# Layer 1's first projection: the bias by a fused eviction on VectorE and an addition on GpSimd, dis applied by ScalarE

### What does this kernel compute?

```python
h = layer_norm(x, gamma1, beta1)
h = h @ Wm1 + bm1                       # 256 -> 512
h = gcn_conv(h, edge_index, W1, b1)     # out[dst] += (h @ W1)[src] * dis[src] * dis[dst], then + b1
h = gelu(h)
y = gcn_conv(h, edge_index, W2, b2)
```

### What does the change do?

The call of `project` for "l1p" becomes a block of its own, unrolled over the 25 tiles. TensorE first spreads the two bias rows over 125 partitions, and ScalarE keeps them in SBUF. Per tile the two bias columns are no longer scaled, transposed, copied or multiplied. VectorE evicts with `row0 * degree + PSUM`, GpSimd adds `row1`, ScalarE applies Gelu and then dis, each in place. The buffers and the order of TensorE's transposes and products stay. (Besides, three semaphores of `project` are not allocated where the norm's statistics were computed before.)

```diff
-        project("l1p", acc1, 2, w11, H, None,
-                lambda t, o: nc.scalar.activation(at(acc, t, 0, H), o, ACT.Gelu), on_scalar=True,
-                aug=b11_r, scale=dis1, store=(table2, acc, H),
-                touch=lambda t: nc.vector.tensor_scalar(at(acc, t, 0, H), at(acc, t, 0, H), col(dis1, t), None, ALU.mult))
+        def grow():
...
+            row0, row1 = flat[:, 2 * H:3 * H], flat[:, 3 * H:4 * H]
+            degree = small[0:P, 5, :]
+            with nc.Block() as block:
+                @block.tensor
+                def _(pe):
+                    for k in range(2):
+                        nc.tensor.matmul(bank[6 + k][0:P, :], ident[0:2, k:k + 1].broadcast_to([2, P]), b11_r[0:2, :],
+                                         start=True, stop=True).then_inc(spread, 1)
+                    def turn(t):
+                        pe.wait_ge(ready, t + (base + 1))
+                        wait_if(pe, copied, t + (base - 1))
...  two transposes
+                    def multiply(t):
+                        pe.wait_ge(copied, t + (base + 1))
+                        wait_if(pe, finished, t + (base - 1))
...  two products with w11
+                    for t in range(TILES + 1):
+                        if t < TILES:
+                            turn(t)
+                        if t:
+                            multiply(t - 1)
+                @block.vector
+                def _(dve):
+                    nc.vector.tensor_tensor(degree, acc1[0:P, :, D], dis1, ALU.mult).then_inc(weighted, 1)
+                    dve.wait_ge(weighted, 1)
...  feed: tile_in = acc1 * dis1, 256 columns; copy: xt = bank, 250 columns
+                    def bias(t):
+                        dve.wait_ge(multiplied, t + (base + 1))
+                        if t == 0:
+                            dve.wait_ge(kept, 1)
+                        nc.vector.scalar_tensor_tensor(at(acc, t, 0, H), row0[0:P, :], col(degree, t), bank[2 + t % 2][0:P, :],
+                                                       ALU.mult, ALU.add).then_inc(finished, 1)
+                    feed(0)
+                    feed(1)
+                    copy(0)
+                    for t in range(TILES):
+                        if t + 2 < TILES:
+                            feed(t + 2)
+                        if t + 1 < TILES:
+                            copy(t + 1)
+                        bias(t)
+                @block.gpsimd
+                def _(pool):
+                    pool.wait_ge(kept, 2)
+                    for t in range(TILES):
+                        pool.wait_ge(finished, t + (base + 1))
+                        nc.gpsimd.tensor_tensor(at(acc, t, 0, H), at(acc, t, 0, H), row1[0:P, :], ALU.add).then_inc(added_in, 1)
+                @block.scalar
+                def _(act):
+                    for k, row in enumerate((row0, row1)):
+                        act.wait_ge(spread, k + 1)
+                        nc.scalar.activation(row[0:P, :], bank[6 + k][0:P, :], ACT.Copy).then_inc(kept, 1)
+                    def bend(t):
+                        act.wait_ge(added_in, t + 1)
+                        nc.scalar.activation(at(acc, t, 0, H), at(acc, t, 0, H), ACT.Gelu).then_inc(bent, 1)
+                    def lift(t):
+                        act.wait_ge(bent, t + 1)
+                        nc.scalar.activation(at(acc, t, 0, H), at(acc, t, 0, H), ACT.Copy, scale=col(dis1, t)).then_inc(lifted, 1)
+                    for t in range(TILES + 1):
+                        if t < TILES:
+                            bend(t)
+                        if t:
+                            lift(t - 1)
+                @block.sync
+                def _(sp):
+                    for t in range(TILES):
+                        sp.wait_ge(lifted, t + 1)
+                        sp.dma_start(node_rows(table2, t, 0, H), at(acc, t, 0, H)).then_inc(stored, 16)
+                    sp.wait_ge(stored, 16 * TILES)
+        grow()
```

More of the change, by code:

```diff
@@ L1047, in project @@
                 touched = sem(f"{name}_touched")
-            if norm is not None:
+            if norm is not None and not normed:
                 own, seen, rooted = (sem(f"{name}_{s}") for s in ("own", "seen", "rooted"))
@@ L1365, in gnn, with feed, copy @@
         sum_over_edges(table1, D + 2, dest=acc1, aside=(skip_path(), weights_d), epilogue=keep_weights)
-        project("l1p", acc1, 2, w11, H, None,
-                lambda t, o: nc.scalar.activation(at(acc, t, 0, H), o, ACT.Gelu), on_scalar=True,
-                aug=b11_r, scale=dis1, store=(table2, acc, H),
-                touch=lambda t: nc.vector.tensor_scalar(at(acc, t, 0, H), at(acc, t, 0, H), col(dis1, t), None, ALU.mult))
+        def grow():
+            base = projected[0]
+            projected[0] += TILES
+            spread, kept, weighted, added_in, bent, lifted, stored = (
+                sem(f"grow_{s}") for s in ("spread", "kept", "weighted", "added", "bent", "lifted", "stored"))
+            row0, row1 = flat[:, 2 * H:3 * H], flat[:, 3 * H:4 * H]
[9 more added lines that the diff above has]
+                        wait_if(pe, copied, t + (base - 1))
+                        for k in range(2):
+                            last = nc.tensor.transpose(bank[t % 2][:, k * P:(k + 1) * P],
+                                                       tile_in[0:P, t % 2, 128 * k:128 * (k + 1)], ident[0:P, 0:P])
+                        last.then_inc(turned, 1)
+                    def multiply(t):
+                        pe.wait_ge(copied, t + (base + 1))
+                        wait_if(pe, finished, t + (base - 1))
+                        for k in range(2):
+                            last = nc.tensor.matmul(bank[2 + t % 2][0:P, :], xt[:, t % 2, k * P:(k + 1) * P], w11[:, k, :],
+                                                    start=(k == 0), stop=(k == 1))
+                        last.then_inc(multiplied, 1)
+                    for t in range(TILES + 1):
[7 more added lines that the diff above has]
+                    dve.wait_ge(weighted, 1)
+                    def feed(t):
+                        wait_if(dve, turned, t + (base - 1))
+                        nc.vector.tensor_scalar(tile_in[0:P, t % 2, 0:D], at(acc1, t, 0, D), col(dis1, t), None, ALU.mult)\
+                            .then_inc(ready, 1)
+                    def copy(t):
+                        dve.wait_ge(turned, t + (base + 1))
+                        wait_if(dve, multiplied, t + (base - 1))
+                        nc.vector.tensor_copy(xt[:, t % 2, 0:2 * P], bank[t % 2][:, 0:2 * P]).then_inc(copied, 1)
+                    def bias(t):
[41 more added lines that the diff above has]
+                    sp.wait_ge(stored, 16 * TILES)
```

### Where does the old version spend its time?

The page is one execution under the profiler, slowest core; times in us unless marked ns, Lnnn a source line. Parts: engine busy times, 40 slices in busy tenths (PEclk is TensorE's granted clock), DMA queues, the critical chain, the costliest instruction groups (busy, mean ns, idle before and its releaser), DMA issues. The chain is left out here.

```text
span 4815.1 us, 83930 instructions
## 1 busy us (share of the span) xinstructions
PE 4297.3 (89%) x14285; PEld 2481.0 (52%) x14286; DVE 3252.8 (68%) x9216; ACT 1537.6 (32%) x5801; POOL 3113.9 (65%) x3148
## 2 busy tenths in 40 slices
PE   4998999939999988889978889798888999889997
PEld 2665655516555422223553334333336888768775
DVE  7676999958888567775345555655544666468886
ACT  4432322222232100000220000100016777667775
POOL 2886777727777367773037776677745777457775
PEclk9999999969999999999975565655569999999998
DMA  3101333323333267773023333333323333267775
GB/s 97 14 2 16 102 103 102 103 66 103 103 103 103 82 183 209 210 210 109 0 78 105 105 105 96 99 105 105 105 72 115 104 105 104 78 171 203 205 205 173
DMA packets 204723, 536.56 MB, mean 111 GB/s; under 512 B 57249, under 2 KB 78812, under 8 KB 204533
## 3 DMA queue, kind: packets, MB, share of 16 engines
q0 software_dynamic: 173600, 493.12, 36.3%
q1 hardware_dynamic: 28238, 41.30, 2.7%
q10 hardware_dynamic: 2820, 1.43, 0.1%
HBM read 502.01 MB, written 33.39 MB: 111 GB/s over the span
## 5 line engine op out<-in xcount | busy, mean ns | idle before, releaser
L902 POOL DMA_INDIRECT G<-table,stage x2080 | 1999.7, 961 | 1103.7 <-issue 631.5
L969 PE MATMUL bank<-G,sel 128*125 128x256 f32 (+2 forms) x4160 | 1916.4, 554 | 219.6 <-DMA G<-table,stage 117.4
L969 PEld LDWEIGHTS bank<-G,sel 128*125 128x125 f32 x4160 | 790.2, 230 | 1452.9 <-DVE sel L916 596.6
L1003 DVE TENSOR_TENSOR acc<-bank,acc 125x258 f32 (+2 forms) x1248 | 638.6, 512 | 425.7 <-PE bank L969 383.3
L1224 PE MATMUL bank<-G,acc 125*128 125x416 f32 x1600 | 701.4, 519 | 86.8 <-ACT acc L1260 84.3
L874 ACT ACTIVATE stage<-src_idx 128x4 int32 (+1 forms) x416 | 82.6, 201 | 1503.8 <-PE bank L969 1464.3
L902 POOL DMA_INDIRECT G<-table_src,stage x416 | 408.5, 982 | 198.6 <-issue 101.5
L1260 ACT ACTIVATE acc<-acc,G 125x128 f32<-125x128 f32 x800 | 281.3, 391 | 723.2 <-DVE acc L1234 710.3
L902 POOL DMA_INDIRECT G<-table_pt,stage x416 | 402.3, 967 | 127.8 <-issue 113.6
L596 POOL DMA_INDIRECT records_s<-acc x225 | 301.4, 1340 | 149.9 <-issue 149.9
L1538 DVE SCALAR_TENSOR_TENSOR G<-bank,wa_b 128x258 f32<-128x258 f32 x624 | 263.9, 423 | 195.3 <-PE bank L1522 190.9
(11 more groups left out here) (283 smaller groups left out, 5578.6 us busy)
## 6 DMA issues: line engine op xcount, KB each, us to landing
G<-table,stage POOLq DMA_INDIRECT x2080, 2.8
G<-table_pt,stage POOLq DMA_INDIRECT x416, 2.8
G<-table_src,stage POOLq DMA_INDIRECT x416, 3.8
table<-acc SPq DMA_DIRECT2D x25, 250.0 KB
table<-acc SPq DMA_DIRECT2D x50, 125.0 KB
records_s<-acc POOLq DMA_INDIRECT x225, 2.7
table<-acc SPq DMA_DIRECT2D x5, 629.9 KB
table_pt<-hbuf SPq DMA_DIRECT2D x25, 126.0 KB
```

Source lines behind the costliest of these rows:

```text
L902: pool.indirect_dma_start(gathered(width, r), None, table, bass.IndirectOffsetOnAxis(ap=stage[:, r:r + 1], axis=0))\
L969: nc.tensor.matmul(bank[r % NPS][0:P, 0:width], sel[:, r % NSEL, :], gathered(width, r), start=True, stop=True).then_inc(summed, 1)
L1003: nc.vector.tensor_tensor(row, summed_in, row, ALU.add).then_inc(added, 1)
```

### How fast was the old version?

| what | value |
|---|---|
| median of the runs | 4824.32 us |
| profiled execution: time, span | 4816.87 us, 4815.1 us |
| busy share of the span: PE, DVE, ACT, POOL | 89%, 68%, 32%, 65% |
| mean granted TensorE clock | 0.874 |
| stage l1p: first VectorE operation, last one | 1617.02 us, ends 1701.74 us |
| busy in 1623.20 to 1700.60 (77.40 us): PE, DVE, ACT, POOL | 77.39, 28.86, 14.30, 0.00 us |
| granted clock in 1602 to 1614, in 1617.0 to 1623.2, in 1623.2 to 1700.6 | 0.50, 0.68, 1.00 |
| mean of VectorE's scaling of 257 columns (L1114), copies of 250 and 125 columns (L1101), product with dis (L1369) | 356, 410 and 266, 465 ns |

### What did the forecast say?

The prediction took TensorE to bound the stage: 29 us saved over 25 tiles, less 5 us at the two ends, gives 24 us saved, or 4800 us, with a range of 4791 to 4815 us.

### Did it help?

The kernel needs nearly the same time, 0.48% less.

The changed kernel takes 4798.4 us (median of five runs, 4795.14 to 4803.4) against 4822.73 us before (five runs, 4817.85 to 4824.64): a ratio of 0.9952, with a 95% interval of 0.9937 to 0.9966. That is 24 us faster. The profiled execution took 4803.4 us, with a span of 4801.5 us.

What follows compares the result with a forecast made beforehand.

Steps and rivals of the forecast that it cites:

- The bound: In the stage of layer 1's first projection, TensorE sets the period: busy all of 77.40 us, 3.24 us a tile.
- The saving per tile: On TensorE, the bias product (1.05 us) and the bias columns' transpose (0.10 us) go; 25 tiles save 29 us.
- The other engines: Per tile VectorE needs 1.46 us, ScalarE two operations of about 0.60, GpSimd's addition 1.2, all below TensorE's 2.09 us.
- VectorE and GpSimd would take turns: Rival, chance 0.15: each VectorE scaling waits for a GpSimd addition, a round of 2.66 us; time about 4815 us.
- The ends: Costs at the stage's ends: about 3 us spreading rows before the first transpose, about 2 us behind the last product.
- what TensorE saves per tile shortens the program: The next stage waits for the last store, so TensorE's saving, 29 us less 5 at the ends, shortens the program.

### Why the time came out near the forecast, and which step missed

**The main cause.** The stage was bounded by TensorE, and the change takes the bias's two-row product and the transposes of its two columns off it: a tile takes 1.93 us instead of 3.24 us. That is worth 25 x 1.31 = 32.8 us if every tile gains it. Of this 21.3 us reached the end of the stage, and the wait for the stores took the largest part of the rest. Leaving the bias out of the kernel before, and changing nothing else, gave the same 1.93 us and 4793.3 us in all; putting a two-row product of zeros back into the changed kernel gave 3.13 us a tile and 4824.7 us, a ratio to the kernel before of 1.0004. So the unrolled streams and the division of the work among the engines gain nothing by themselves.

**The bound, as forecast.** That TensorE sets the period held: before, it was busy for 77.39 of 77.40 us, and after the change there was 0.1 us of idle time in front of its 100 products.

**The saving per tile, sized too small.** The prediction took 1.05 us for the product, from its start to the next transpose, and 0.10 us for the transpose of the bias columns, in all 29 us. The product measured 1.20 us when it alone was put back, and the rest, 0.11 us (3.24 less 3.13), is the bias columns. The missing 0.15 us lies outside the product's own interval: the products in front of it took 1.81 us instead of 1.72, and the transposes behind it 0.27 instead of 0.21. The weight loads on either side of the small product came after 0.76 us without a load, together with the work that needed them; that this is the reason is likely, but no run shows it apart. The prediction also counted the gain for all 25 tiles, and the first two gained only 0.2 and 0.9 us (3.99 and 2.37 us from product to product, 4.18 and 3.24 before): the granted clock there was 0.50 and 0.74 in the changed kernel, 0.76 and 1.00 before.

**The other engines, as forecast.** GpSimd's addition of 125x512 took 1.31 us (estimated 1.2), VectorE's eviction 0.75 us (0.69 by a similar one), Gelu 0.63 us and the scaling on ScalarE 0.71 us (0.60 each), all within 1.93 us. The Trainium skill, GPSIMD Engine Reference, "Engine selection", calls GpSimd about two times slower for operations with two inputs; VectorE's 125x512 addition of the next stage, with one input in PSUM, takes 0.69 us, so the trace agrees. That VectorE and GpSimd would take turns, each scaling waiting for an addition, was a rival with a chance of 0.15, and it did not come: VectorE's scaling takes 0.35 us (0.36 before, with one column more), its copy 0.41 us as before, and the addition 1.31 us beside a scaling and 1.26 or 1.27 us in the last tiles, where none follows.

**The ends, sized roughly.** For the spreading of the rows ahead of the first tile 3 us were forecast. The time from the first operation to the first product with w11 grew from 2.25 to 3.44 us in the changed kernel's trace, and was 4.87 us in two variants of it with the same head (the product of zeros put back; the stores split). The two spreading products took 2.31 us in the first trace, at a granted clock of 0.83, and 3.74 us in the other two, at 0.50. Behind the last product the prediction counted 2 us more; from the first operation on the finished product to the end of the last one it went from 1.12 us (1700.62 to 1701.74) to 3.98 us (1674.60 to 1678.58), 2.9 us more. The new chain of eviction, addition, Gelu and scaling accounts for about 2.2 of them (0.75 + 1.26 + 0.63 + 0.70 us). The other 0.6 is the scaling of the tile before: ScalarE's stream puts each tile's scaling behind the Gelu of the next tile, so the last two scalings run one after the other at the very end. The prediction had no term for this order.

**The step that failed: "what TensorE saves per tile shortens the program", less the two ends.** The stores were left out. A tile's store is 125 rows of 2 KB, 256,000 bytes. At 3.24 us a tile that is 79 GB/s, at 1.93 us it would be 132 GB/s. The DMA moved 119 GB/s from 1640 to 1660 us and 127 GB/s from 1660 to 1684 us, after compute had ended too, always with a share of 0.33 of the 16 engines. From the first store to the end of compute (1633.75 to 1678.58 us) it moved 120 GB/s on average, 5.4 of the 6.4 MB, so four tiles' stores were still to come. The wait between the last operation and the next stage grew from 4.5 to 9.9 us, so 5.4 us of the saving were given back. The low rate is not all of it: with the product of zeros put back the stores kept pace (83 GB/s, share 0.27), and the wait was still 6.0 us, 1.4 more than before. There as here the last two scalings, and so the last two stores, come together at the end; this order is the likely reason for the 1.4 us, but no run changed it. With each store of the changed kernel split into 120 and 5 rows the wait was 3.1 us, the share 0.50 in the loop, and the whole time 4789.0 us. The Trainium skill, DMA: Bandwidth & Descriptors, "Why a DMA increments its semaphore by 16 and not by 1", says that a copy runs on the largest number of engines up to 16 that divides the slowest dimension of both its sides, which is 5 for 125 rows and 15 for 120. The traces agree: 5 of 16 is 0.31, beside a share of 0.33, and 15 of 16 is 0.94, beside 0.90 to 1.01 in the microsecond (1678.5 to 1679.5) in which the split stores ran at 320 to 361 GB/s.

**The sum.** In the stage: 30.7 us gained between the first product and the first operation on the last one (81.35 before, 50.63 after), less 1.2 at the head, 2.9 in the last chain and 5.4 for the stores, which leaves 21.3 us (89.25 less 67.94, with rounding). The 30.7 us are 2.1 less than 25 x 1.31, most of it in the first two tiles with their lower clock. The prediction had 29 - 5 = 24 us for the stage, 2.7 too much: the saving per tile that it sized too small and the ends that it sized too large (5 us, where 4.1 came) partly cancel against the slow first tiles and the stores, which it left out. The medians differ by 24 us, with an interval of 0.34% to 0.63% (16 to 30 us); parts of the program that did not change differ by up to 8 us between traces. That the whole time comes as near as this to the forecast is in part chance.

### What carries over to other kernels?

Before a stage is made faster, divide the bytes that it stores by its new period and set that beside the DMA share and the GB/s of the trace: a share that stands still in the loop and goes on after compute has ended is the next bound. Here two stores of 120 and 5 rows in place of one of 125 took the wait from 9.9 to 3.1 us. The cost of a small product is what its removal or its return changes in the period (1.20 us here), not the length of its row (1.05 us between starts), because the work beside it can take longer too. An operation moved to an idle engine costs its latency once, in the last tile, and nothing per tile as long as it fits into the period. Where one engine applies two operations to each tile, look at the order in its stream: an operation placed behind the next tile's work starts a tile later than it could, and the last ones pile up at the end.

### What did the runs show of the hardware?

- Stores of 125 rows of 2 KB moved 119 to 127 GB/s with a DMA share of 0.33 while several of them waited; in stores of 120 and 5 rows the same bytes kept up with the loop at 132 GB/s and a share of 0.50, and reached 178 GB/s on average in the last 2.6 us and 361 GB/s, with a share of about 1, in half a microsecond.
- Loads of two-row weights started with their product, after 0.76 us without a load; between two products with w11 the loads of 128-row weights came every 0.43 us, 0.24 us after the one before, beside the running products.
- At the start of the stage the granted clock was at its lower level (0.50, 1.2 of 2.4 GHz) although TensorE was busy for most of it: in the changed kernel it was 0.83 on average while the rows were spread (busy 2.26 of 2.30 us) and 0.50 in the first tile (2.10 of 2.20 and 2.50 of 2.50 us), whose products took 3.78 us against 1.88 us later.
